# Attention layers of a graph network: the loop over units of four chunks, as a loop or written out

## The diff under test

`lunits` yields the six looped turns from a loop at build time instead of a hardware loop. So each engine's stream holds all turns in sequence; counts and addresses are constants. On VectorE the register base of `Own` goes, with the bookkeeping around it. The instructions that compute, their order and the semaphores are the same.

```diff
 def lunits(eng):
 
     yield 0, FILL
-    with eng.Fori(1, ECHUNK // LU) as i:
+    for i in range(1, ECHUNK // LU):
         yield i, RUN
     yield ECHUNK // LU, DRAIN
...
                 own = Own(v, ch)
-                count = LU * (98 if first else 104)
-
...
                 for i, part in lunits(v):
-                    own.base = v.snap((i - 1) * count) if part == RUN else None
-                    own.before = own.n
                     for t in lsteps(part, LS):
...
-                    if part == RUN:
-                        assert own.n == own.before + count, (own.n - own.before, count)
-                        own.n = own.before + (ECHUNK // LU - 1) * count
```

## The computation

```python
def _L1_gnn_ref(x, edge_index, W, att_src, att_dst, bias):
    src = jnp.concatenate([edge_index[0], loop])
    dst = jnp.concatenate([edge_index[1], loop])
    h = x @ W
    e = jax.nn.leaky_relu(a_s[src] + a_d[dst], NEG_SLOPE)
    m = jax.ops.segment_max(e, dst, num_segments=N)
    p = jnp.exp(e - m[dst])
    denom = jax.ops.segment_sum(p, dst, num_segments=N)
    alpha = p / denom[dst]
    out = jax.ops.segment_sum(h[src] * alpha[:, None], dst, num_segments=N)
    return out + bias
...
x = _layernorm(x + _L0_gnn_ref(...), axis=-1)   # the same with 4 heads, a hyperbolic map before and after
x = _layernorm(x + _L1_gnn_ref(...), axis=-1)
x = _layernorm(x + _L2_gnn_ref(...), axis=-1)   # recurrent layer
x = _layernorm(x + _L3_gnn_ref(...), axis=-1)   # message layer
```

## Where the time went without the edit

| what | value |
|---|---|
| median time | 6626.96 us |
| profiled execution, its own time | 6630.34 us |
| span in the trace | 6628.6 us |
| VectorE busy over the span | 77% |
| ScalarE, GpSimd, TensorE busy over the span | 40%, 53%, 66% |
| layer 0 in the span, first to last score line of VectorE | 1074.1 to 1846.4 us |
| layer 1 in the span, last score line of VectorE | 2694.4 us |
| 1260 to 1381 us (one turn of layer 0): VectorE, GpSimd, ScalarE, TensorE busy | 105.95, 79.55, 61.75, 39.12 us |
| 2070 to 2745 us (most of layer 1): VectorE, GpSimd, ScalarE, TensorE busy | 561.74, 388.79, 392.51, 276.60 us |

### Profiler output for the unedited kernel

The page is one execution under the profiler, slowest core; times in us unless marked ns, Lnnn a source line. Parts: engine busy times, 40 slices in busy tenths (PEclk is TensorE's granted clock), DMA queues, the critical chain, the costliest instruction groups (busy, mean ns, idle before and its releaser), DMA issues. The chain is left out here.

```text
span 6628.6 us, 70495 instructions
## 1 busy us (share of the span) xinstructions
PE 4389.9 (66%) x15481; PEld 2583.5 (39%) x15481; DVE 5108.8 (77%) x12778; ACT 2670.2 (40%) x5657; POOL 3521.9 (53%) x3057
## 2 busy tenths in 40 slices
PE   0133310333323343399999999799999996988886
PEld 0023310222221222255555555455555553544443
DVE  5768885998958788577777776799999994777775
ACT  2337751555535565322222222233333333444443
POOL 0007776666617666154444440566666544777776
PEclk9567765655565666699999999899999998999998
DMA  4227764666635666344444442444444434665653
GB/s 84 74 61 193 195 172 122 199 202 204 196 120 201 208 223 205 129 139 140 139 137 136 136 138 96 135 137 137 136 136 143 137 118 149 191 181 180 184 178 109
DMA packets 784836, 1010.78 MB, mean 152 GB/s; under 512 B 110593, under 2 KB 621252, under 8 KB 783130
## 3 DMA queue, kind: packets, MB, share of 16 engines
q1 hardware_dynamic: 552242, 567.62, 29.0%
q0 software_dynamic: 96208, 213.87, 11.3%
q10 hardware_dynamic: 136080, 226.42, 10.0%
HBM read 652.65 MB, written 354.98 MB: 152 GB/s over the span
## 5 line engine op out<-in xcount | busy, mean ns | idle before, releaser
L2476 PE MATMUL r_pm<-r_hm,r_w 128*128 128x448 f32 x3584 | 1367.4, 540 | 1.8 <-DVE r_at L2672 1.8
L2431 POOL DMA_INDIRECT r_r<-hr,r_idx x784 | 1011.2, 1290 | 305.1 <-issue 213.9
L2626 DVE SCALAR_TENSOR_TENSOR r_hm<-r_types,r_ht 128x896 f32<-128x896 f32 x896 | 1038.1, 1195 | 136.2 <-PE r_pm L2476 98.7
L2476 PEld LDWEIGHTS r_pm<-r_hm,r_w 128*128 128x128 f32 x3584 | 673.3, 190 | 628.2 <-issue 614.4
L1620 PE MATMUL y_pt<-ident,y_xn 128*128 128x128 f32 x784 | 181.3, 423 | 816.5 <-ACT y_xn L1657 816.5
L1154 POOL DMA_INDIRECT own0s<-q_r,place_i x392 | 393.6, 1004 | 552.0 <-DVEq L1380 441.3
L1566 POOL DMA_INDIRECT y_r<-own,y_idx x392 | 503.9, 1285 | 119.5 <-issue 119.2
L1566 POOL DMA_INDIRECT y_r<-t,y_idx x392 | 424.7, 1083 | 119.5 <-issue 119.2
L2819 POOL DMA_INDIRECT out<-f_xn,f_odx x392 | 416.7, 1063 | 127.8 <-issue 118.9
L1620 PEld LDWEIGHTS y_pt<-ident,y_xn 128*128 128x128 f32 x784 | 159.5, 226 | 830.6 <-ACT y_xn L1657 830.6
L2811 POOL DMA_INDIRECT f_r<-x,f_idx x392 | 393.6, 1004 | 143.3 <-issue 118.3
(11 more groups left out here) (539 smaller groups left out, 10615.1 us busy)
## 6 DMA issues: line engine op xcount, KB each, us to landing
r_lines<-lin SPq DMA_DIRECT2D x112, 896.0 KB, 6.3
f_lines<-lin SPq DMA_DIRECT2D x56, 1344.0 KB
states<-y_r SPq DMA_DIRECT2D x56, 952.0 KB, 10.1
x<-y_xn ACTq DMA_DIRECT2D x56, 896.0 KB, 4.5
r_types<-lin SPq DMA_DIRECT2D x112, 448.0 KB, 4.0
y_se<-own0s SPq DMA_DIRECT2D x28, 959.0 KB, 7.9
own<-q_r SPq DMA_DIRECT2D x98, 266.0 KB, 5.2
t<-y_tr ACTq DMA_DIRECT2D x28, 924.0 KB, 3.9
```

What stands on the lines that cost most here:

```text
L2431: pool.indirect_dma_start(out=r[u % 4][:, q, :], out_offset=None, in_=g.hr[n], in_offset=bass.IndirectOffsetOnAxis(ap=idx[u % 4][:, q:q + ...
L2476: last = mm(pm[:, a, 0:HALF], w[:, k, :], hm[:, k, a * HALF:(a + 1) * HALF], start=(k == 0), stop=(k == TYPES - 1))
L2626: nc.vector.scalar_tensor_tensor(hm[:, k, :], types[u % 2][:, 0, :], float(k), ht[u % 2][:, :], ALU.is_equal, ALU.mult).then_inc(masked, 1)
```

## Forecast, written ahead of the run

The prediction took VectorE to set the pace in both attention layers. It summed 88 us for jumps plus 5 for register arithmetic minus 6 given back to 87 us saved, predicting 6540 us, between 6522 and 6565 us.

## Measured

The edit saved 1.3% of the run time.

The kernel after takes 6539.41 us (median of 4 runs, 6537.5 to 6541.22) against 6627.6 us before (4 runs, 6626.05 to 6630.07). The ratio is 0.9866 with a 95% interval of 0.9854 to 0.9878, so 88 us are gone. The profiled execution took 6540.55 us, its span is 6538.8 us, 89.8 us shorter than the span before.

The account below looks back on a forecast made before the run.

Parts of the forecast that it names:

- refill of the instruction stream: Before the loop body's first instruction: VectorE's ten idle gaps, 91.7 us together, are the jump back and its instruction refill.
- First term: At the ten jumps back, five per attention layer: 91.7 us less about 0.4 us staying at each, so 88 us goes.
- Second term: Between lines 1767 and 1945: constants replace VectorE's register arithmetic, saving 0.1 us for each of 48 chunks, 5 us at most.
- Third term: Mainly layer 1: without gaps in which ScalarE and TensorE catch up, VectorE waits more, giving back some 6 us.
- much more slack: Both attention layers: VectorE sets the pace, busy 105.95 of 121 us and 561.74 of 675 us; other engines have more slack.
- The way to the other side: Attention chunks: straight code starves VectorE about 2.5 us in each of 48, 120 us against 88, time 6655 us; slower 0.04.

## Looking back

### Why the prediction was right

The forecast was 6540 us, and 6539.41 us was measured. It rested on a sum of three terms: 88 us for the jumps, 5 us for register arithmetic, and 6 us given back by waits for ScalarE. The traces bear out the first. The other two were each too small by more than 10 us and nearly cancel, so that the forecast hits to 1 us is in part luck.

**Main cause.** The 88 us come from VectorE's ten jumps back. In the looped kernel VectorE stood still at each until the code behind the jump had been fetched, 91.7 us in all. With VectorE's stream alone written out the kernel was at 0.9867 of its time, against 0.9866 for the whole change; with the four other streams written out and VectorE looped it was at 0.9999. VectorE sets the pace of layer 0 and did so in layer 1, so a gap in its stream goes into the time whole, while the jumps of the other engines fall into time that they wait anyway.

**The forecast that the gap is the refill of the instruction stream.** With loop and registers in place and only a prefetch hint for the jump added, the kernel was 46 us faster and the gap in layer 0 fell from 5.2 to 1.3 us. In layer 1 the gap fell from about 13 to 8.0 us only. With two turns for each jump the kernel was 61 us faster, with the 4 gaps left summing to 28.2 us. The trace of the looped kernel shows the fetch itself: at each of the five jumps of layer 0 VectorE stands still for about 4.5 us with one instruction packet in that time, and at each of the five of layer 1 twice, for about 7 and 5 us, with one packet each. The forecast took the gap as one refill and did not say why it was longer in layer 1. The Trainium skill, Runtime: NRT & Kernel Launch, section Instruction fetch mechanics, says that a taken branch whose target is outside the current two-page window "forces a DMA fetch of the target page before execution can continue"; the trace agrees, with the packets named above and a gap of 5.2 or about 13 us at each jump; the size of that window no run here shows. The Trainium skill, Advanced Engine Details and Errata, section Control Flow Timing, puts a compare-and-branch at about 108 ns. The trace agrees where the jump is not taken: at the loop's end in layer 0 the branch starts at 1846.1 us and the next instruction at 1846.2 us. Where the looped kernel jumps back, the next instruction starts 4.5 us after the branch or later.

**First term: 88 us for the jumps.** Ahead of the first instruction of a chunk's body, the first score line, the idle time that the profile puts down to "issue" was 26.0 us in layer 0 and 65.7 us in layer 1. At each of those ten places stands an ordinary wait now, in which VectorE waits for its own last instruction, 0.28 us in layer 0 and 0.18 us in layer 1. That is 24.6 + 64.8 = 89.4 us. This term was right.

**Second term: 5 us for register arithmetic, mis-sized.** It was taken from the stretch between the first score line and the last mixing line of layer 0 alone, 25.27 us in one looped chunk against 25.18 us in the last. That chunk was the shortest of the loop: the 24 looped chunks take 25.50 us on average there, and the same chunks of the kernel after 25.34 us, which is 3.7 us for the 24. In all, about 21 us went outside of the jumps, part of it known only as a remainder. In layer 0 the other 21 ordinary waits before the first score line fell from 12.0 us to 21 x 0.28 = 5.9 us, and of the 34.3 us that the layer lost, 34.3 - 24.6 - 6.1 = 3.6 us are left for the body: 9.7 us together. In layer 1 the same waits fell by 3.8 us (7.6 to 21 x 0.18). The layer lost 57.3 us, although 19.3 us of new waiting came in, so 57.3 + 19.3 - 64.8 - 3.8 = 8.0 us are left for the body: 11.8 us together. The ordinary waits (0.57 us on average in the loop of layer 0) had no part in the forecast's sum. They fell to 0.28 us with VectorE alone written out too, and stayed at 0.58 us with the hint, where VectorE keeps its registers. The body's part in layer 1 is a remainder, and no run isolates it.

**Third term: 6 us given back by ScalarE, mis-sized.** VectorE's wait for ScalarE's scaled rows rose from 9.6 to 28.9 us, 19.3 us. The direction and place were forecast, but not that ScalarE and TensorE would become the pace of layer 1. The forecast gave the other engines much more slack, by their busy time. But ScalarE and TensorE wait for each other in turn, and busy time (392.51 of 675 us for ScalarE, 276.60 us for TensorE) does not count these waits. In the looped kernel ScalarE's second step of a chunk waited for VectorE 24 times there, now 5 times. A chunk of layer 1 took 25.9 us on average with the gaps. Two early chunks without any gap or wait for ScalarE took 23.06 us, but from then on the layer went at the round of ScalarE and TensorE, 23.9 us a chunk.

The three terms are 89.4 + 21.5 - 19.3 = 91.6 us, of which 1.9 us is lost outside of the layers.

**The way to the other side, that straight code starves VectorE, did not come.** It was priced at 2.5 us a chunk, for which no row of the profile was given. In the kernel after, no "issue" idle time stands before the first score line any more, and in layer 0 the waits there that are not for gathers are 0.28 us long. The instruction queues moved 306 packets (261 + 45) and 2.88 MB before, and 303 packets (246 + 57) and 2.94 MB after. So the looped turns had been fetched again each time too, and writing them out costs hardly any further traffic.

### What to carry to other kernels

When an engine that sets the pace runs a long loop body, look at the idle time before the first instruction of the body: an "issue" entry as often as the loop jumps back was the price of the loop here, and writing out that one stream took it away. Where that is too much code, two turns for each jump already gave 61 us of the 89 us. The streams of the other engines can stay loops; here they were worth nothing. Before adding a saving per chunk to the sum, check how far the next engine is behind: when a gap goes, the wait for the second slowest engine limits what is gained. Busy time alone does not show it: here ScalarE, busy for 58% of layer 1, waited in turn with TensorE and became the pace.

### What the runs showed of the hardware that was not expected

- The gap at the jump back is not one number: it goes with the instruction packets that are fetched one after the other behind the jump. It was 5.2 us in layer 0 with one packet, and about 13 us in layer 1 with two, the second when VectorE's sequencer had handled two more instructions. With two turns in the body, layer 1 had two packets 0.3 us apart and a gap of 8.9 us. With the hint, the gaps were 1.3 us with no packet and 8.0 us with one. A body of twice the length did not make it longer.
- The packet started 2.7 us after the branch in layer 0 and 5.4 to 5.8 us after it in layer 1. No run shows why, and why the hint spared layer 1 only one of its two packets is open too.
- A loop whose body is long saves hardly any instruction traffic: 2.88 MB with loops, 2.94 MB written out.
- VectorE's wait for its own last instruction is longer when the count that it compares with comes from a register: 0.57 us on average between two chunks of layer 0 with registers, 0.28 us with constants.
